# Mamba-style bidirectional layer: the far half of each sequence reached through a state at token 128, and the backward decay operands written by ScalarE

## The diff under test

The running sums of the decay restart at token 128. The off-diagonal unit of each sequence goes. In its place, per group of four sequences, stands one slot with the decay from token 128 to each query of the far block (one exponent matmul without a mask, for all four sequences at once), multiplied by C, and then by a state: the near block's B (turned by TensorE, copied by ScalarE) times its values, scaled with the decay up to token 128 (sums by TensorE, exponential by ScalarE, scaling by VectorE). So there are 36 slots per direction in place of 48: per group eight diagonal units and a far slot, fifth of nine. Two more groups of eight value matmuls per four sequences add the far part into the same banks. The eight backward decay operands are written by ScalarE after every second exponential of forward slots 16 to 30, in place of VectorE. The last addition of the forward result to X moves from after unit 44 of 48 to after slot 35 of 36. Several small tiles are laid over others to make room, three blocks of constants are added to the weights, and a fixed pattern takes the place of two unused ones in the constants.

```diff
+DIAG = 2 * G
+SLOTS = DIAG + 1
+NEAR = B * TT
+ALL = J * SLOTS
...
+        def near_unit(k):
+            i = k % DIAG
+            return k // DIAG * G + i // 4 * 2 + i % 2, i % 4 // 2
+        def slot_of(k):
+            i = k % DIAG
+            return k // DIAG * SLOTS + i + (i >= 4)
+        def block_of(d, which):
+            return which if d == 0 else 1 - which
...
+                def exponent(n):
+                    k = None if n % SLOTS == 4 else n // SLOTS * DIAG + n % SLOTS - (n % SLOTS > 4)
+                    count = ALL * d + n
+                    if count >= 4:
+                        pe.wait_ge(s["M decay"], count - 3)
+                    if k is None:
+                        j = n // SLOTS
+                        if d == 1 and j == 0:
+                            pe.wait_ge(s["M far key"], 1)
+                        queries = j * T + block_of(d, 1) * P
+                        nc.tensor.matmul(ps[:, n % 4, :], CB("far_key") if d == 0 else far_key[:, j, :],
+                                         query_side[d][:, :, queries:queries + P], start=True, stop=True).then_inc(s["M exponent"], 1)
+                        return
+                    b, which = near_unit(k)
+                    j, g = b // G, b % G
+                    nc.tensor.matmul(ps[:, n % 4, :], CB("identb"),
+                                     CB("mask_below" if d == 0 else "mask_above").unsqueeze(1).to_broadcast([P, HEADS, P]),
+                                     start=True, stop=False)
+                    c0 = j * T + block_of(d, which) * P
+                    nc.tensor.matmul(ps[:, n % 4, :], key_side[d][g // 2][:, g % 2, c0:c0 + P],
+                                     query_side[d][:, :, c0:c0 + P], start=False, stop=True).then_inc(s["M exponent"], 1)
+                    if k % 4 == 0:
+                        if k < 8:
+                            pe.wait_ge(s["M B split"], G * d + (2 if k == 0 else 4))
+                        if k >= 8:
+                            pe.wait_ge(s["M gram"], ALL * d + slot_of(k - 5) + 1)
+                        for i in range(4):
+                            one, piece = near_unit(k + i)
+                            at0 = block_of(d, piece) * P
+                            mm = nc.tensor.matmul(ps[:, 4 + k // 4 % 2, i * P:(i + 1) * P],
+                                                  bz[:, one % G, one // G, at0:at0 + P],
+                                                  cpj[:, one // G, at0:at0 + P], start=(i == 0), stop=(i == 3))
+                        mm.then_inc(s["M CB"], 1)
+                def near_products(k):
+                    b, which = near_unit(k)
+                    j, blk = b // G, block_of(d, which)
+                    if k % DIAG == 0 and 4 * d + j >= 2:
+                        pe.wait_ge(s["M y"], 4 * d + j - 1)
+                    if k == 0 and d == 0:
+                        pe.wait_ge(s["M far exponents"], 1)
+                    pe.wait_ge(s["M gram"], ALL * d + slot_of(k + 1) + 1)
+                    c0 = (b % G // 2) * T + blk * P
+                    for i in range(2):
+                        for one in range(2):
+                            g = (b + one) % G
+                            for pair in range(2):
+                                h = 2 * pair + i
+                                rows = slice(E2 * one + C * pair, E2 * one + C * (pair + 1))
+                                mm = nc.tensor.matmul(ps[rows, 6 + j % 2, c0:c0 + P], xdt[:, j * TT + blk, g, h, :],
+                                                      gram[:, (k + one) % 6, h * P:(h + 1) * P],
+                                                      start=(i == 0), stop=(which == 0 and i == 1))
+                            if i == 1:
+                                mm.then_inc(s["M products"], 1)
+                def far_products(j, pair_of_batches):
+                    if j == 0 and pair_of_batches == 0:
+                        pe.wait_ge(s["M far states saved"], 2 * (d + 1))
+                    if pair_of_batches == 0:
+                        pe.wait_ge(s["M gram"], ALL * d + SLOTS * j + 5)
+                    else:
+                        pe.wait_ge(s["M far products"], 2 * (J * d + j) + 1)
+                    c0 = pair_of_batches * T + block_of(d, 1) * P
+                    for i in range(2):
+                        for one in range(2):
+                            g = 2 * pair_of_batches + one
+                            for pair in range(2):
+                                h = 2 * pair + i
+                                rows = slice(E2 * one + C * pair, E2 * one + C * (pair + 1))
+                                mm = nc.tensor.matmul(ps[rows, 6 + j % 2, c0:c0 + P], far_state[C * g:C * (g + 1), j, h, :],
+                                                      far_gram[C * g:C * (g + 1), j % 2, h * P:(h + 1) * P],
+                                                      start=False, stop=(i == 1))
+                    mm.then_inc(s["M far products"], 1)
+                for n in range(ALL + 5):
+                    if n < ALL:
+                        exponent(n)
+                    if n == 1:
+                        if d == 0:
+                            for i, name in enumerate(("M_after", "M_before")):
+                                mm = nc.tensor.matmul(ps[:, 6, i * E2:(i + 1) * E2].rearrange("p (j r) -> p j r", j=J), W(name),
+                                                      dtt.rearrange("p (j q) r -> p j q r", q=TT)
+                                                      [:, :, i, ROWS * i:ROWS * i + G * HEADS], start=True, stop=True)
+                            mm.then_inc(s["M far sums"], 1)
+                        for j in range(J):
+                            c0 = j * T + block_of(d, 0) * P
+                            mm = nc.tensor.matmul(ps[:, 7, j * P:(j + 1) * P], bp[:, c0:c0 + P], W("ident"),
+                                                  is_transpose=True, start=True, stop=True)
+                        mm.then_inc(s["M B turned"], 1)
+                    if n == 6:
+                        pe.wait_ge(s["M B by token"], d + 1)
+                        pe.wait_ge(s["M x far"], 2 * (d + 1))
+                        for j in range(J):
+                            for g in range(G):
+                                mm = nc.tensor.matmul(ps[C * g:C * (g + 1), 7, j * E2:(j + 1) * E2], b_turned[:, j, C * g:C * (g + 1)],
+                                                      x_far[:, j, g, :], start=True, stop=True)
+                        mm.then_inc(s["M far states"], 1)
+                    j, slot = n // SLOTS, n % SLOTS
+                    if slot == 5 and j < J:
+                        near_products(DIAG * j)
+                    if slot == 7 and j < J:
+                        near_products(DIAG * j + 2)
+                    if slot == 0 and j > 0:
+                        far_products(j - 1, 0)
+                    if slot == 1 and j > 0:
+                        near_products(DIAG * (j - 1) + 4)
+                    if slot == 3 and j > 0:
+                        near_products(DIAG * (j - 1) + 6)
+                    if slot == 4 and j > 0:
+                        far_products(j - 1, 1)
+                    if d == 1 and n == ALL + 3:
                         project_last(0)
...
+                for n in range(ALL):
+                    count = ALL * d + n
                     act.wait_ge(s["M exponent"], count + 1)
                     if count >= 3:
                         act.wait_ge(s["M gram"], count - 2)
                     nc.scalar.activation(decay[:, n % 3, :], ps[:, n % 4, :], ACT.Exp).then_inc(s["M decay"], 1)
-                    if n % 12 == 8 and n > 12:
-                        squares(d, n // 12 - 1)
+                    if n == 1:
+                        act.wait_ge(s["M B turned"], d + 1)
+                        nc.scalar.activation(b_turned, ps[:, 7, :].rearrange("p (j r) -> p j r", j=J), ACT.Copy)\
+                            .then_inc(s["M B by token"], 1)
+                    if d == 0 and n == 2:
+                        act.wait_ge(s["M far exponents"], 1)
+                        nc.scalar.activation(far_w.rearrange("p a j r -> p (a j r)"), far_w.rearrange("p a j r -> p (a j r)"),
+                                             ACT.Exp, scale=-1.0).then_inc(s["M far weights"], 1)
+                    if d == 0 and 16 <= n < 16 + 2 * (G + HEADS) and n % 2 == 0:
+                        k = n // 2 - 8
+                        if k == 0:
+                            act.wait_ge(s["M backward sums"], 1)
+                        sums = c3[:, :, :, 0:P]
+                        if k < G:
+                            dst, scale, bias = key_side[1][k // 2][:, k % 2, :], W("key_rows")[:, k:k + 1], W("query_ones")[:, k:k + 1]
+                        else:
+                            h = k - G
```

(127 more changed lines are left out.)

36 lines of the change are left out of this document (20 added, 16 removed).

## The computation

```python
def _ssd(xh, dt, A, Bm, Cm):
    xdt = xh * dt[..., None]
    dA = dt * A
    Acs = jnp.cumsum(dAc, axis=2)
    Lmat = jnp.exp(_segsum(dAc.transpose(0, 1, 3, 2)))
    Y_diag = jnp.einsum('bcln,bcsn,bchls,bcshp->bclhp', Cc, Bc, Lmat, xc)
    decay_st = jnp.exp(Acs[:, :, -1:, :] - Acs)
    states = jnp.einsum('bcln,bclh,bclhp->bchpn', Bc, decay_st, xc)
    chunk_decay = jnp.exp(Acs[:, :, -1])
    def step(carry, inp):
        st, dec = inp
        return (st + carry * dec[:, :, None, None], carry)
    ...
    Y_off = jnp.einsum('bcln,bchpn,bclh->bclhp', Cc, prev, jnp.exp(Acs))
    return (Y_diag + Y_off).reshape(b, l, h, p)
...
    y = _ssd(xh, dt, A, Bm, Cm) + xh * D[None, None, :, None]
    yg = y.reshape(b, l, D_INNER) * jax.nn.silu(z)
    yn = yg * jax.lax.rsqrt(jnp.mean(yg * yg, -1, keepdims=True) + EPS) * norm_w
    return yn @ out_proj
h_f = _mamba3(x, fwd...)
h_b = _mamba3(x[:, ::-1, :], bwd...)[:, ::-1, :]
return h_f + h_b
```

## The kernel as it stood

| what | value |
|---|---|
| median of 3 runs | 705.34 us (702.5 to 706.99) |
| the profiled execution | 704.57 us, its span 702.8 us |
| forward loop in the chain that ended last | about 543.5 to 591.7 us |
| backward loop in the same chain | about 609.4 to 655.2 us |
| 568 to 580 us (12 us) | PE busy 11.38, DVE 11.92, ACT 7.41 us, granted clock 1.00 |
| 632 to 644 us (12 us) | PE busy 12.00, DVE 10.62, ACT 7.76 us, granted clock 1.00 |

### Profiler output for the unedited kernel

One profiled execution on the slowest core, in us unless ns is written; L12 is line 12 of the kernel. 1 busy time (PEld: TensorE's weight loads), 2 busy tenths in 40 slices (PEclk: granted clock), 3 DMA queues, 4 the chain that ended last, 5 costly groups with the idle time before them and its releaser, 6 DMA issues.

```text
span 702.8 us, 10857 instructions
## 1 busy us (share of the span) xinstructions
PE 495.8 (71%) x3968; PEld 275.7 (39%) x3969; DVE 318.9 (45%) x732; ACT 331.7 (47%) x1105; POOL 0.2 (0%) x4
## 2 busy tenths in 40 slices
PE   5654555556887599999845666666567899899743
PEld 2221222223653466766513333333323454455311
DVE  1175000006874678888560000000038996488643
ACT  2232333333674667777533333333345566666521
POOL 0000000000000000000000000000000000000000
PEclk9655555556999999999975555555578999999966
DMA  4000000000000000000000000000042100000000
GB/s 183 0 2 1 0 1 1 0 1 0 2 1 1 0 2 1 2 1 1 1 0 1 0 1 1 0 1 1 0 99 52 39 24 2 0 2 2 1 9 32
DMA packets 9390, 8.26 MB, mean 12 GB/s; under 512 B 3314, under 2 KB 9074, under 8 KB 9204
## 3 DMA queue, kind: packets, MB, share of 16 engines
q1 hardware_dynamic: 9332, 7.50, 3.7%
HBM read 4.88 MB, written 0.52 MB: 8 GB/s over the span
## 4 chain that ended last, share of the span: by engine, by line
PE 56%; ACT 16%; DVE 16%; issue 7%; SPq 1%; DMA 1%; DVEq 1%; ACTq 0%
PE ps L296 16%; ACT arena L314 10%; PE ps L274 4%; PE ps L279 3%; PE ps L793 3%; PE ps L771 3%; PE ps L616 2%; PE ps L759 2%; PE ps L603 2%; PE ps L599 2%; PE ps L755 2%; PE ps L630 2%; DVE arena L1225 2%; DVE arena L1234 2%; PE ps L236 2%
## 5 line engine op out<-in xcount | busy, mean ns | idle before, releaser
L296 PE MATMUL ps<-arena,wsb 16*16 16x16 f32 (+1 forms) x1024 | 131.2, 206 | 116.7 <-ACT arena L314 111.1
L314 ACT ACTIVATE arena<-ps 16x16 f32<-16x16 f32 (+1 forms) x512 | 96.0, 188 | 191.9 <-PE ps L296 191.9
L296 PEld LDWEIGHTS ps<-arena,wsb 16*16 16x16 f32 (+1 forms) x1024 | 76.2, 118 | 200.0 <-ACT arena L314 186.6
L320 DVE TENSOR_TENSOR X<-X,ps 128x128 f32<-128x128 f32 x16 | 4.6, 289 | 199.6 <-PE ps L279 199.5
L1362 DVE TENSOR_TENSOR arena<-arena,ps 128x512 f32<-128x512 f32 x96 | 62.2, 683 | 16.4 <-PE ps L771 8.0
L951 ACT ACTIVATE arena<-ps,arena 128x128 f32<-128x128 f32 (+1 forms) x128 | 52.4, 418 | 31.2 <-DVE arena L1226 31.1
L1038 ACT ACTIVATE arena<-ps 128x512 f32<-128x512 f32 x96 | 54.0, 595 | 25.0 <-PE ps L759 17.2
L1225 DVE TENSOR_REDUCE arena<-ps 128x2 f32<-128x512 f32 (+1 forms) x48 | 33.0, 688 | 18.6 <-PE ps L599 11.2
L616 PE MATMUL ps<-wsb,arena 128*128 128x128 f32 x192 | 30.4, 281 | 13.5 <-DVE arena L1234 13.5
L603 PE MATMUL ps<-arena 128*128 128x256 f32 x128 | 34.8, 395 | 0.0
L1234 DVE TENSOR_TENSOR arena<-arena 128x512 f32<-128x512 f32 x48 | 33.2, 692 | 1.7
(11 more groups left out here) (247 smaller groups left out, 733.6 us busy)
## 6 DMA issues: line engine op xcount, KB each, us to landing
arena<-xn SPq DMA_DIRECT2D x16, 128.0 KB, 2.5
wsb<-weights SPq DMA_DIRECT2D x1, 1916.5 KB, 8.8
arena<-w SPq DMA_DIRECT2D x20, 64.0 KB
wsb<-weights SPq DMA_DIRECT2D x1, 549.5 KB, 4.7
X<-x SPq DMA_DIRECT2D x1, 512.0 KB, 3.5
out<-arena SPq DMA_DIRECT2D x2, 256.0 KB, 2.3
arena<-w_biases SPq DMA_DIRECT2D x20, 17.0 KB
csb<-consts SPq DMA_DIRECT2D x1, 160.0 KB, 8.7
```

The lines of the kernel that those rows point to most:

```text
L296: nc.tensor.matmul(step_columns(k, rows, r), w_state, states[0:rows, :, :, t].rearrange("p g j -> p (g j)"), start=False, stop=True, skip_ ...
L314: nc.scalar.activation(states[0:rows, :, :, t + 1].rearrange("p g j -> p (g j)"), step_columns(t // STEP_BANK, rows, t % STEP_BANK), func) ...
```

## On the chip

The edit hardly moved the run time (-0.47%).

The changed kernel took 701.17 us, median of 12 runs (699.83 to 703.91), against 705.17 us for the kernel before (12 runs): a ratio of 0.9953, 95% interval 0.9932 to 0.9974. So it is faster, by 4.0 us in the first set of runs and 5.6 us in the second; 701.17 us lies in the forecast range, and both ratios are within 1%.

What follows compares the result with a forecast made beforehand. The prediction took TensorE to set the pace of both scan loops. Its terms, 14 - 12 + 2 = 4 us saved from the 705.17 us kernel, gave a forecast of 701 us, range 694 to 707.5 us.

Steps and rivals of the forecast that it cites:

- +14, -12 and +2 us: Whole kernel: about 14 us off TensorE's path, 12 us given back in added costs, 2 us returned by relieving VectorE.
- TensorE's pace: Both scan loops: a sequence group costs TensorE 9.3 us instead of 11.07 us, about 14 us less over eight groups.
- uneven placing of products: Scan loops: products placed unevenly within the nine slots of a group cost 1 us.
- The making of the states: Both directions: TensorE's transposes and state products cost 4 us; VectorE's chain, due before TensorE passes slot 6, 2 us.
- ScalarE's operands: Forward loop, slots 16 to 30: eight operands bring ScalarE to about 19 us where TensorE needs 15.5, 3 us more.
- VectorE's relief: Forward loop: taking eight operands from a nearly full VectorE returns perhaps 2 us.
- The last addition: End: the forward result's last addition comes after the last slot, so ScalarE's last normalisation starts behind it, costing 1.5 us.
- setup: Setup for the change, place not specified: 0.5 us more.

Runs made afterwards that it cites:

- the second: The changed kernel run again without any edit, beside the follow-up experiments, against the kernel before: 699.49 against 705.08 us, ratio 0.9917 (0.9890 to 0.9945).

## Review

### Why the prediction was right, and where its sum was not

The main cause of the gain is that TensorE had set the pace of both loops, and the change gives it less to do: a group of four sequences takes nine slots and 9.53 us where it took twelve units and 11.07 us, 12.3 us less over eight groups. Both figures are from the backward loops. The forward loop kept this pace after the change too (9.53 and 9.75 us); in the kernel before it kept TensorE's pace from unit 12 on, except in two stretches of four units that took 0.9 and 0.7 us more. With the making of the states left out, the two loops took 43.4 and 44.4 us against 50.2 and 50.9 us before: 13.4 us less. Making the states takes back 6.7 us (45.9 and 48.6 us with them). The unchanged projections between the loops take 2.05 us more at a lower clock. That leaves 4.6 us in the trace, and 4.0 and 5.6 us in two sets of timed runs.

The forecast of 701 us was met (701.17 us), but its sum of +14, -12 and +2 us has terms that missed and cancelled, which is luck:

- **TensorE's pace.** Forecast 9.3 us for a group and 14 us in all; measured 9.53 us and 12.3 us. The missing part is mostly the first wide matmul behind a product call, 0.32 us where the others show 0.22 us, for the two added calls, which the forecast priced without it. A further 1 us was put down for the uneven placing of products, so the two terms together were 13, near the measured 12.3.
- **The making of the states**, 4 us of work and 2 us of waits. Measured 6.7 us, with the making of the states left out in one traced run. The size was near, its make-up was not: about 2.4 us of it is a low clock that was not forecast, and the backward loop pays 4.3 us of it. There ScalarE's four normalisation passes delay an exponential, VectorE stands idle 1.69 us for it although the scaling it does next does not need it, and TensorE idles 2.00 us before the state products. With that scaling one slot earlier the backward stage took 45.07 us instead of 48.63 us, only 0.7 us more than without any states (44.35 us).
- **ScalarE's operands, 3 us.** Oversized. The forecast took 1.12 us for one pass, from another line; the passes took 1.23 to 1.32 us. But the forecast added up recorded durations (0.6 us for an exponential, and the pass), and these overlap: successive passes with two exponentials between them start 2.09 us apart (569.71, 571.79 and 573.88 us). TensorE needs 2.12 us for two slots (9.53 / 9 x 2), so ScalarE, busy 12.0 of 12 us, just kept up, and lagged only at the loop's end. With the operands back on VectorE the forward loop was 1.65 us shorter, about 1.2 us apart from the clock. The Trainium skill, ScalarE: Activation LUTs, section What ACT_TABLE_LOAD costs, gives 186 ns, 0.833 ns per element and about 93 ns for each per-partition operand; an estimate from that page for 1,024 elements with scale and bias is 1.23 us, and the trace agrees with 1.23 to 1.32 us.
- **VectorE's relief, 2 us back.** This step failed. With the operands moved to ScalarE in the kernel before, and nothing else, VectorE was busy 3.4 us less, the forward loop was 0.9 us longer and the kernel took 704.93 us, ratio 1.0006 (0.9979 to 1.0034). In the kernel before, TensorE had no idle while VectorE wrote the operands (busy 11.08 of 11.08 us for twelve units); at most 0.7 us, in the four units behind them, could have come back. So a busy share of 11.9 of 12 us did not make VectorE the limit. The forecast had 3 us lost on ScalarE and 2 us won on VectorE, both oversized; their net loss of 1 us is close to the 0.9 us measured here, which is luck too.
- **The last addition, 1.5 us.** This failed too: it costs nothing. Behind the backward loop ScalarE's next normalisation step waits for a projection by TensorE, 1.9 us before the change and 1.9 us after it, and the addition is done within that wait. The 0.5 us for setup was not measured by itself.
- **The clock was not in the sum at all.** At the end of the forward loop VectorE's gating of the last group but one (two passes, 1.4 us) stands two slots before the last instead of five. VectorE works on without a pause, and TensorE idles 1.94 us for the last two Gram tiles (0.55 us before the change); that the gating's place makes the difference is read from the trace, no run moved it. TensorE's granted clock then falls from 1.00 (2.4 GHz) to 0.50 (1.2 GHz). The last products and the projections run at that: 2.9 us. This is shown by a run in which nine matmuls that nothing reads filled the idle: the clock stayed at 1.00, the loop took 45.00 us instead of 45.87 us and the projections 12.49 us instead of 14.53 us. The Trainium skill, TensorE: Matmul & The Clock Gate, section What's actually happening, says that "the default state is throttled, and activity releases the throttle"; the trace agrees, with 0.50 behind the idle and 1.00 again further on in the projections (594 to 597 us). At the backward start the fall costs another 1.5 us (47.11 us in the one run with the same 2.00 us of idle in which it did not come, 48.63 us where it did).

How they cancelled: without the states the terms of the forecast add up to 10 us saved (14 for the pace, 2 for VectorE, less 3, 1, 1.5 and 0.5), and 13.4 us was measured with the states left out, so 3.4 us too little. The states cost 6.7 us and not 6 (about 0.9 and 1.5 us of the 6.7 is the low clock within the loops), and the low clock in the projections another 2.05 us, so 2.7 us too little on the other side. So the total was met by luck in part: the main step, that TensorE sets the pace, was right and its size near (12.3 us against 14 us), the two steps on VectorE's relief and on the last addition were not, and the clock was not seen.

What stays open: the cost of the states rests on one traced run without them; the timed medians of the changed kernel and its three variants with states lie at 698.0 to 699.5 us, and the runs of each spread by 3 to 7 us, so the 2.9 and 3.6 us that two of the variants saved in their traced stages are not confirmed in totals. The clock of unchanged stages differs between runs: four unchanged matmuls took 2.00 us in one trace and 3.60 us in another.

### What to carry to other kernels

Price a shorter loop by the engine on its chain, and then look at its two ends. With fewer units behind it, work that used to be absorbed (a gate, a normalisation, a handover) becomes idle on TensorE, and some 2 us of that can halve the clock of the unchanged stage behind it, as it did here. Freeing a nearly full engine that the chain doesn't pass through gave nothing here; and work that an in-order engine has ready should be issued ahead of the instruction that waits, not behind it.

### What was unexpected of the hardware

- An idle of 1.5 to 2.0 us on TensorE at a loop's end was followed by a granted clock of 0.50 for some 3 to 6 us of work, in all five traces of kernels with the far slots in which the gap was left open. In the backward loop the same 2.00 us of idle was followed by the fall in three traces and not in a fourth; an idle of the same length does not always do it. Why is not settled.
- Filling such a gap with work that nobody reads shortened the stages around it by 2.9 us (45.87 and 14.53 us to 45.00 and 12.49 us).
- A ScalarE pass from bf16 with a scale and a bias per partition over 1,024 elements took 1.23 to 1.32 us, VectorE's for the same operand 0.54 us.
- The three stages repeated to 0.01 us between two traces of the changed kernel, while the totals of one kernel spread by 3 us.
